# Storing the scaled weights in two halves behind slabs 4 and 5, with the wait for them three evictions later

## What was changed

One store of each of the two `w_parts` tensors (512 KB each) was issued behind slab 6. Now `w_parts[0]` is stored behind slab 4 and `w_parts[1]` behind slab 5, each after the two splits that it holds. ScalarE's wait for both stores stands ahead of the fourth eviction of tile 8 instead of the first. TensorE turns slab 8 into `ct` only after that fourth eviction.

```diff
@@ sync engine, stores of the first stage
                 for o in OWN[t]:
                     store_own(o)
                 store_slab(t)
-                if t == HELD - 2:
-                    sp.wait_ge(w_split, 4)
-                    for l in range(2):
-                        sp.dma_start(wparts_dram[l], w_parts[l][:, :, :, :].rearrange("p h q f -> p (h q f)")
-                                     ).then_inc(w_stored, 16)
+                if 3 < t < 6:
+                    sp.wait_ge(w_split, 2 * t - 6)
+                    sp.dma_start(wparts_dram[t - 4], w_parts[t - 4][:, :, :, :].rearrange("p h q f -> p (h q f)")
+                                 ).then_inc(w_stored, 16)
@@ ScalarE, quick_copies
                 for t in range(1, NT):
-                    if t == HELD:
-                        act.wait_ge(w_stored, 32)
                     own = OWN[t]
                     quick_copy(t, 0)
...
                     if 3 < t < 6:
                         w_high(2 * t - 7)
+                    if t == HELD:
+                        act.wait_ge(w_stored, 32)
                     quick_copy(t, 3)
```

## The program it belongs to

```python
N, E, F, MAXK = 3125, 50000, 256, 32
# layer 0: two graph convolutions over src, dst
def _layer(x, rows, cols, vals, W, b):                 # vals = 1 / degree of the row
    neigh = segment_sum(vals[:, None] * x[cols], rows, num_segments=N)
    return relu(concatenate([x, neigh], axis=1) @ W.T + b)
# layer 1
h_self, h_neigh = feat @ W_self, feat @ W_neigh
h_sparse = _maxk(h_neigh, 32)                          # the 32 largest of each row kept
return h_self + segment_sum(h_sparse[src], dst) / maximum(deg, 1)[:, None]
# whole
x = layernorm(x + L0(x, src, dst, W0, b0, W1, b1))
x = layernorm(x + L1(x, W_self, W_neigh, src, dst))
```

## The kernel as it stood

| | us |
|---|---|
| time, median of 3 runs | 677.92 (676.73 to 679.54) |
| span of the profiled execution | 680.0 |
| TensorE matmul busy | 650.4 (96%) |
| VectorE busy | 496.9 (73%) |
| ScalarE busy | 338.8 (50%) |
| GpSimd busy | 108.6 (16%) |

### Its profile

The page is one execution under the profiler, slowest core; times in us unless marked ns, Lnnn a source line. Parts: engine busy times, 40 slices in busy tenths (PEclk is TensorE's granted clock), DMA queues, the critical chain, the costliest instruction groups (busy, mean ns, idle before and its releaser), DMA issues.

```text
span 680.0 us, 11272 instructions
## 1 busy us (share of the span) xinstructions
PE 650.4 (96%) x3982; PEld 337.4 (50%) x3983; DVE 496.9 (73%) x1274; ACT 338.8 (50%) x654; POOL 108.6 (16%) x187
## 2 busy tenths in 40 slices
PE   8788899999988999999999999999999999999996
PEld 3466566676534444444444444444444444444442
DVE  8898969999768788787882587878878855643333
ACT  3768779999768576767673233333333320000000
POOL 3001122222111001010110323222232210000000
PEclk9898979999999899999999999999999999999999
DMA  8643635555521111111112556565656423310000
GB/s 205 116 130 108 214 120 167 171 167 167 158 67 46 31 37 40 33 44 31 46 32 69 158 159 186 153 190 152 180 163 178 137 80 115 116 31 24 25 28 23
DMA packets 39543, 73.09 MB, mean 107 GB/s; under 512 B 3120, under 2 KB 32207, under 8 KB 39481
## 3 DMA queue, kind: packets, MB, share of 16 engines
q1 hardware_dynamic: 39481, 72.30, 35.8%
HBM read 38.91 MB, written 33.38 MB: 106 GB/s over the span
## 4 chain that ended last, share of the span: by engine, by line
PE 81%; DVE 10%; ACT 3%; DMA 2%; issue 2%; SPq 0%; POOL 0%; DVEq 0%; POOLq 0%; ACTq 0%
PE pair L1557 34%; PE bank L1681 10%; PE pair L1681 10%; PE bank L1481 6%; PE bank L1455 5%; PE bank L1447 4%; PE pair L1455 4%; PE pair L1367 4%; DVE hots L637 2%; PE bank L1461 1%; DVE tree L820 1%; DMA own_in<-own_dram 1%; DMA wparts_dram<-w_parts 1%; PE pair L1346 1%; PE bank L1467 1%
## 5 line engine op out<-in xcount | busy, mean ns | idle before, releaser
L1557 PE MATMUL pair<-xs,ct 125*128 125x512 f16 x625 | 143.7, 380 | 0.0
L1557 PE MATMUL pair<-a,ct 125*128 125x512 f16 x625 | 142.8, 379 | 0.0
L637 DVE TENSOR_TENSOR hots<-iota,jobs 125x1792 f16<-125x1792 f16 (+1 forms) x100 | 103.1, 1064 | 5.0 <-PE pair L1367 4.4
L1557 PEld LDWEIGHTS pair<-a,ct 125*128 125x128 f16 x625 | 61.1, 99 | 68.1
L1557 PEld LDWEIGHTS pair<-xs,ct 125*128 125x128 f16 x625 | 60.9, 100 | 67.6 <-issue 1.4
L1068 ACT ACTIVATE slab<-pair 125x875 f16<-125x875 f32 (+1 forms) x100 | 83.3, 854 | 13.2 <-PE pair L1367 8.6
L1226 ACT ACTIVATE a<-ct 125x1000 f16<-125x1000 f16 (+1 forms) x75 | 80.2, 1069 | 8.2 <-DMA c_dram<-slab 7.3
L1681 PE MATMUL bank<-xs,ct 125*128 125x512 f16 (+1 forms) x325 | 71.5, 379 | 0.0
L1681 PE MATMUL pair<-xs,ct 125*128 125x512 f16 x300 | 66.4, 379 | 0.0
L529 POOL TENSOR_TENSOR own_in<-own_in,bias_sb 125x256 f32<-125x256 f32 x50 | 38.2, 765 | 168.3 <-DMA own_in<-own_dram 168.2
L1301 ACT ACTIVATE sd<-mv,epsb 125x1 f32<-125x1 f32 x25 | 7.4, 294 | 113.9 <-DVE mv L1004 113.9
(11 more groups left out here) (205 smaller groups left out, 829.7 us busy)
## 6 DMA issues: line engine op xcount, KB each, us to landing
c_dram<-slab SPq DMA_DIRECT2D x25, 683.6 KB
ct<-c_dram SPq DMA_DIRECT2D x25, 683.6 KB
own_in<-own_dram SPq DMA_DIRECT2D x50, 125.0 KB
own_dram<-own SPq DMA_DIRECT2D x25, 125.0 KB
own_dram<-own_st SPq DMA_DIRECT2D x25, 125.0 KB
x_in<-in_x_dram SPq DMA_DIRECT2D x25, 125.0 KB
z_dram<-z_st SPq DMA_DIRECT2D x25, 125.0 KB
a<-z_dram SPq DMA_DIRECT2D x5, 625.0 KB
```

The costliest lines, as they stand in the source:

```text
L637: v.tensor_tensor(hots[k][:, :, :, :].rearrange("p w g (a d) -> p (w g) a d", d=2), iota, job, ALU.is_equal).then_inc(win_hot, 1)
L1557: ins = mm(agg[k % 3][0:lhs.shape[1], :], lhs, parts[l][:, t, :], start=t == 0, stop=t == NT - 1, skip_group_check=True)
```

## Measured

The kernel needs nearly the same time, 0.33% less.

| | before | changed |
|---|---|---|
| time, median of 22 runs each, us | 677.93 (675.83 to 680.70) | 676.17 (673.39 to 678.12) |
| ratio, 95% interval | | 0.9967 [0.9952, 0.9983] |
| span of the profiled execution, us | 680.0 | 671.6 |
| mean granted clock of that execution | 0.984 | 0.994 |

The change saves 1.8 us at the median, under 0.5%; 5.7 us were forecast. (The ratio is the changed kernel's time over that of the kernel before.) The two traces lie 8.4 us apart, far more than the medians. Time is 1.8 us above span in the changed kernel's profiled execution (673.4 to 671.6), so the profiled execution of before took about 681.8 us, more than any of its 22 runs, while the changed kernel's was the second fastest of its 22.

What follows compares the result with a forecast made beforehand. The prediction put the slab stage's loop of TensorE, ScalarE and VectorE on the path that sets the end, its chain running through the second weight store. 3.15 + 2.6 = 5.7 us off 677.9 gave 672.3 us, range 670.3 to 675.0.

Steps and rivals of the forecast that it cites:

- the wait: Ahead of tile 8's first eviction: ScalarE idle 3.15 us until the second weight store lands; forecast to come back.
- 2.6 us for the clock: Tile 8: TensorE at 0.50 from 86 to 92 us makes it 9.2 us against tile 12's 6.6; 2.6 us to gain.
- The stores found room behind slabs 4 and 5: DMA engines 0.32 and 0.57 busy there; both halves, about 1.9 us each, should have landed by 77 us.
- the way to a slower kernel: Tiles 6 and 7: halves delay slab stores, first evictions stop ScalarE, one with a clock drop; 682 us, slower 0.04.
- The smaller case it named: Behind the wait at tile 8: the clock drops all the same, only 3.15 us come back, 674.8 us.
- the likeliest case: Tile 8: wait and clock drop both go, 5.7 us off 677.9, giving 672.3 us; faster 0.84.

## Afterwards

### Why the prediction was right about the wait and wrong about the clock

**What caused the measured gain.** ScalarE no longer waits for the store of the scaled weights ahead of tile 8's first eviction. This wait was 3.15 us in the first trace of the kernel before, 3.26 in the second, and around the change no wait for a store is left. Among executions with a mean clock of 0.994 and above the changed kernel and its single parts took 673.48 us against 676.46, 3.0 us less. Moving only the stores gave 675.10 us and moving only the wait 675.12, against 677.69 for the kernel before: each alone removes the wait, and together they do no more (675.14 when the changed kernel was run again). With the wait left in place and only its clock drop filled, nothing came back (678.14 us against 677.52).

**The step that failed: 2.6 us for the clock.** The prediction added to the wait the half-clock stretch behind it, six microseconds at 0.50, as the difference between 9.2 us of tile 8 and 6.6 us of tile 12, and got 5.7 us and a time of 672.3. The price is right for an execution that has the stretch: from trace to trace tile 8 fell from 9.2 to 6.65 us, and the way from tile 7's first eviction to tile 9's by 5.5 us. It is wrong for the median. With the wait kept and TensorE kept busy through it, the clock of the traced execution stayed at 1.00 and tile 8 took 6.45 us, but the kernel's median was 678.14 us, a ratio of 0.9997 [0.9975, 1.0019] to the kernel before. A stretch standing in most executions would have given 2.6 us there, unless others came up in its place, which no run excludes. Either way the 2.6 us don't reach the median.

The executions' clocks point the same way. The stretch was 6.8 us long in both traces of the kernel before. Another one, between 30 and 40 us, stood in all eight traces, for at least 3.4 us. Together they would hold 10.2 us at half clock, which lowers the mean of 680 us to 0.9925. In 28 of 64 executions of the kernel before the mean was 0.994 or more. If these had the early stretch as all the traced ones did, they can't have held the full stretch behind tile 8. How many of the other 36 did isn't known.

**How the trace misled.** Both traces of the kernel before came from its slow edge. The first had a span of 680.0 us, which with the 1.8 us between time and span is 681.8, 3.9 us above the median and above all of its 22 runs; the second was 682.3, the highest of 10. Each held four half-clock stretches ahead of the end of the program, of 6.8, 3.4, 6.8 and 3.4 us, 20.4 us together, at a mean clock of 0.984. The median of the mean clocks of the kernel before was 0.992. The 0.008 between them are 5.4 us of 680, or about 11 us at half clock: a typical execution held only about half of what the traces show. A warning could be read before any run, as the span of the profiled execution alone lay 2.1 us above the median time; the sum didn't use it.

**Why the difference of medians is less than 3.0 us.** It was 1.8 us in the first comparison (22 runs each) and about 2.5 in the second; the intervals, 0.9952 to 0.9983 and 0.9937 to 0.9983, overlap. The mean clock over all executions was 0.9918 before and 0.9909 for the changed kernel and its parts, and 0.0009 of 676 us is 0.6 us. A part of this can lie at the end of the program, where a low clock costs nothing. The traces of these kernels show where such stretches fall now and then: in tile 3 (51 to 55 us), and at 214 to 219 us behind 2.4 us in which TensorE waits for VectorE. Filling the idle stretches of TensorE ahead of both with matmuls gave 674.13 us. Whether the changed kernel truly meets them more often, or this is the draw of these runs, stays open.

**What was right.** The stores found room behind slabs 4 and 5: the DMA engines were 0.60 and 0.73 busy there, the halves landed by 74 us, and no eviction waited for a slab's store, so the way to a slower kernel that the prediction named (682 us) didn't happen. The smaller case it named, that the clock drops all the same, only 3.15 us come back and the time is 674.8, was nearer than the likeliest case, but the measured 676.17 lies above the range of 670.3 to 675.0 as well: even that case took the wait for the whole of the difference and gave the clock no part in it.

### What to carry to other kernels

Before a trace prices a clock drop, compare its own execution with the measured times: if it is slower than their median, some of the half-clock stretches it shows may be missing from the median execution. Here the wait stood in all three traces with the weights' store and its wait in their old places, the half-clock stretch behind it in the two that left TensorE idle. Price the wait in full and its clock drop by the share of executions that can hold it, which their mean clocks bound. To learn a drop's price alone, keep the wait and fill it with matmuls whose results are unused; and of a change in two parts, run each alone, since here either was enough.

### What the runs showed of the hardware

Much the same idle stretch of TensorE is followed by a clock of 0.50 in one execution and of 1.00 in another of the same code. In tile 3 the first trace of the changed kernel held 1.00, with TensorE busy for 1.42 and 0.93 us of the two stretches of 2 us from 46 to 50 us. The second trace of the same kernel fell to 0.50 at 51 us, though TensorE had done more there, 1.91 and 0.83 us. The early part of the kernel before and of its version with matmuls added in tile 8 is also the same code: TensorE was busy for 0.87 and 0.86 us from 12 to 14 us, and the clock stayed at 1.00 in the one and was 0.50 from 15 to 22 us in the other. At 212 us TensorE did 0.00 and 0.04 us of work in 2 us, and the clock stayed at 1.00 in the changed kernel and fell to 0.50 with only the stores moved:

```profile
48.00:50.00 2.00, 0.93 (x4) 0.41 (x4) 1.90 (x6) 0.57 (x1) 0.00 (x0) 1.00 0.71 238
...
52.00:54.00 2.00, 1.84 (x24) 1.45 (x22) 1.93 (x8) 1.96 (x5) 0.00 (x0) 1.00 0.00 0
...
212.00:214.00 2.00, 0.00 (x0) 0.00 (x0) 1.83 (x6) 1.93 (x4) 0.97 (x1) 1.00 0.11 38
214.00:216.00 2.00, 1.82 (x10) 0.92 (x11) 1.48 (x5) 0.53 (x2) 0.00 (x0) 1.00 0.00 0
```

These are stretches of the changed kernel's first trace. The Trainium skill's page "TensorE: Matmul & The Clock Gate", in "What's actually happening", says of the activity window by which the clock is set that it is free-running and "doesn't reset when your kernel starts", and that the first rise of the clock therefore moves from run to run. The two outcomes behind one idle stretch (1.00 and 0.50) agree with this. No run here fixed where the window lay, so that this decides the outcome is an inference and not measured here.
